# A dt projection ordered by input slices, and a shorter softplus series, in a Mamba-2 and MLP kernel

**Trace summary.** One profiled execution on the slowest core, in us unless ns is written; L12 is line 12 of the kernel. 1 busy time (PEld: TensorE's weight loads), 2 busy tenths in 40 slices (PEclk: granted clock), 3 DMA queues, 4 the chain that ended last, 5 costly groups with the idle time before them and its releaser, 6 DMA issues.

```text
span 1822.4 us, 32928 instructions
## 1 busy us (share of the span) xinstructions
PE 1764.4 (97%) x10359; PEld 1480.5 (81%) x10359; DVE 1393.5 (76%) x1505; ACT 1127.3 (62%) x2125; POOL 721.7 (40%) x696
## 2 busy tenths in 40 slices
PE   5999999999999999999999999999999999799998
PEld 4788788888888788878888888888887888678877
DVE  6788868886888868886888688877888688874444
ACT  2788638873788458854887378837885488432221
POOL 1266215641456135522653156414661256223310
PEclk8999999999999999999999999999999999799999
DMA  4332113320333023311331123202330233102201
GB/s 142 103 111 104 58 35 105 113 81 6 109 101 116 8 69 121 98 40 51 104 121 58 35 90 111 98 6 86 110 115 17 74 99 107 47 16 78 80 19 41
DMA packets 58054, 140.42 MB, mean 77 GB/s; under 512 B 7120, under 2 KB 18672, under 8 KB 49840
## 3 DMA queue, kind: packets, MB, share of 16 engines
q1 hardware_dynamic: 58032, 140.13, 23.3%
HBM read 137.49 MB, written 2.62 MB: 77 GB/s over the span
## 4 chain that ended last, share of the span: by engine, by line
PE 76%; issue 11%; DVE 7%; POOL 4%; ACT 1%; DMA 0%; DVEq 0%; POOLq 0%; SPq 0%; ACTq 0%
PE pz L432 7%; PE pz L434 7%; PE pz L433 7%; PE px L432 7%; PE px L434 7%; PE px L433 7%; PE pd L508 6%; PE pw L518 4%; PE pw L497 4%; PE pd L531 4%; PE pd L533 4%; PE pd L532 4%; PE pw L488 3%; DVE ysum L1091 2%; DVE u L980 1%
## 5 line engine op out<-in xcount | busy, mean ns | idle before, releaser
L763 ACT ACTIVATE L<-Ab,a_col 128x128 f32<-128x128 f32 x1024 | 306.9, 389 | 13.4 <-POOL a_col L1383 5.7
L980 DVE SCALAR_TENSOR_TENSOR u<-px,convx,u 128x1022 f32<-128x1022 f32 (+2 forms) x216 | 276.2, 1279 | 26.1 <-DVE u L980 10.0
L432 PE MATMUL pz<-hT_hi,wz_hi 128*128 128x512 f32 (+1 forms) x664 | 272.6, 411 | 0.9 <-DVE u L980 0.9
L432 PE MATMUL px<-hT_hi,wx_hi 128*128 128x512 f32 (+1 forms) x664 | 267.5, 403 | 0.9 <-DVE u L980 0.8
L434 PE MATMUL px<-hT_hi,wx_lo 128*128 128x512 f32 (+1 forms) x664 | 261.0, 393 | 0.0
L434 PE MATMUL pz<-hT_hi,wz_lo 128*128 128x512 f32 (+1 forms) x664 | 260.8, 393 | 0.0
L433 PE MATMUL pz<-hT_lo,wz_hi 128*128 128x512 f32 (+1 forms) x664 | 259.7, 391 | 0.0
L433 PE MATMUL px<-hT_lo,wx_hi 128*128 128x512 f32 (+1 forms) x664 | 259.0, 390 | 0.0
L1016 DVE TENSOR_TENSOR L<-L,G 128x1024 f32<-128x1024 f32 x128 | 168.5, 1355 | 89.8 <-ACT L L775 89.8
L531 PE MATMUL pd<-wo_hi,y_hi 128*128 128x512 f32 x512 | 205.1, 401 | 4.1 <-DVE y_lo L1079 4.1
L294 POOL TENSOR_TENSOR xsd<-xs,w_st 128x384 f32<-128x384 f32 x126 | 102.0, 831 | 252.7 <-DVE xs L1022 252.7
(11 more groups left out here) (166 smaller groups left out, 3654.2 us busy)
## 6 DMA issues: line engine op xcount, KB each, us to landing
Ab<-acum_scr SPq DMA_DIRECT2D x64, 1024.0 KB, 4.7
wx_raw<-in_wpair SPq DMA_DIRECT2D x73, 256.0 KB, 3.0
wz_raw<-in_wpair SPq DMA_DIRECT2D x73, 256.0 KB, 3.1
wo_raw<-in_wo SPq DMA_DIRECT2D x64, 256.0 KB, 2.6
wx_raw<-in_w1T SPq DMA_DIRECT2D x10, 256.0 KB, 2.9
wz_raw<-in_w3T SPq DMA_DIRECT2D x10, 256.0 KB, 2.9
wo_raw<-in_w2T SPq DMA_DIRECT2D x10, 256.0 KB, 3.0
y<-in_hT SPq DMA_DIRECT2D x4, 512.0 KB, 6.5
```

What stands on the lines that cost most here:

```text
L432: e.matmul(ps[0:rows, b, :], w_hi[:, k, 0:rows], hT_hi[:, k, t], start=(k == 0), stop=False)
L763: a = e.activation(L[:, h, c, :], Ab[:, h, c * P:(c + 1) * P], ACT.Relu, bias=a_col[:, c, h:h + 1], scale=-1.0)
L980: e.scalar_tensor_tensor(u3[:, :, back:LEN], ps[:, :, 0:LEN - back], w(TAPS - 1 - back), u3[:, :, back:LEN], ALU.mult, ALU.add).then_inc(s ...
```

**Old kernel.**

- time, median of 3 runs: 1825.15 us (1824.9 to 1825.88)
- the profiled execution's own time: 1824.19 us
- its span in the profile: 1822.4 us
- TensorE busy: 1764.4 us, 97%
- VectorE busy: 1393.5 us, 76%
- ScalarE busy: 1127.3 us, 62%
- GpSimd busy: 721.7 us, 40%
- the six steps of line 1136: 8.46 us

**Reference program.**

```python
zxbcdt = hidden_states @ in_proj_w.T
gate = zxbcdt[..., :DIN]
xBC = zxbcdt[..., DIN:DIN + CONV_DIM]
dt = zxbcdt[..., DIN + CONV_DIM:]
...
A = -jnp.exp(A_log)
dt = jax.nn.softplus(dt + dt_bias)
...
xs = x * dt[..., None]
Adt = A[None, None, :] * dt
...
Ac = jnp.transpose(chunk(Adt), (0, 3, 1, 2))
A_cumsum = jnp.cumsum(Ac, axis=-1)
```

**Modification.** The dt projection passes its own order of steps: for each slice of the input, batch 0 and then batch 1. The wait for a slice is still made at batch 0 of that slice. The series for the logarithm has five fitted coefficients instead of the seven of the exact series, so two passes over the tile less, and the number of softplus steps falls from 15 to 13.

```diff
-        NSP = 15
+        ATANH = (0.3333333951321416, 0.19999355623542417, 0.14310103703406146, 0.10699280244049751, 0.12196954129740635)
+        NSP = 13
...
-            project(po, y_hi[:, 0, 0:KH, :], y_lo[:, 0, 0:KH, :], before=split_wait).then_inc(pe_dt, 1)
+            project(po, y_hi[:, 0, 0:KH, :], y_lo[:, 0, 0:KH, :], steps=[(b, k) for k in range(KH) for b in range(BATCH)],
+                    before=split_wait).then_inc(pe_dt, 1)
...
-            step(e.tensor_scalar(t7, t5, 1.0 / (15 * 16.0 ** 7), None, ALU.mult))
-            for k in (6, 5, 4, 3, 2, 1):
-                step(e.scalar_tensor_tensor(t7, t7, 1.0 / ((2 * k + 1) * 16.0 ** k), t5, ALU.add, ALU.mult))
+            step(e.tensor_scalar(t7, t5, ATANH[4] / 16.0 ** 5, None, ALU.mult))
+            for k in (4, 3, 2, 1):
+                step(e.scalar_tensor_tensor(t7, t7, ATANH[k - 1] / 16.0 ** k, t5, ALU.add, ALU.mult))
```

**Predicted.** The prediction took the first 47 us as one serial chain of TensorE's dt projection and VectorE's softplus. Savings of 2.5 us (series) and 1.1 us (order) sum to 3.6 us, giving 1821.5 us, range 1820.3 to 1822.9 us.

**Outcome.** Change in run time: -0.3%.

The changed kernel takes 1820.22 us, the median of 10 runs (1817.34 to 1821.95), against 1825.14 us for the kernel before (10 runs, 1824.47 to 1826.26). That is 4.9 us by the medians; the ratio is 0.997, with a 95% interval of 0.996 to 0.998. The forecast was 1821.5 us with a range of 1820.3 to 1822.9 us: the direction is right, the gain was put too small, and the measured median lies 0.08 us outside the range, far less than the spread of the ten runs. The profiled execution took 1820.41 us, with a span of 1818.6 us.

A forecast was written before the change was run, and what follows sets the result against it.

The forecast's parts named there:

- every microsecond of the start counts one for one: First 47 us, a serial chain: later TensorE work is dense, so time saved here shortens the whole kernel equally.
- Two steps less, 2.5 us: Softplus series on VectorE: two steps go, each 1.24 us plus about 0.02 us between two, saving 2.5 us.
- One step of the series still pays for GpSimd's pass: Softplus series on VectorE: the step that pays for GpSimd's pass over a weight tile will still be there.
- The new order, put at 1.1 us: dt projection on TensorE, slice by slice: gains 0.8 us, or 1.4 us if the fast level comes sooner; taken as 1.1.
- The cap: Softplus start: VectorE's own parameter pass ends at 15.36 us, limiting the new order's gain to 1.4 us.
- The clock after the softplus: Transposes, prefix sums or thin stretch near the end: shifted clock changes lengthen them and eat the gain, 1825.5 us.
- nothing else of the kernel is touched: Rest of the 1825 us, outside the startup chain: the change was taken to leave it as it was.

**Why the prediction was right in its mechanism and too small in its size.**

**The main cause is the startup chain, shortened in two places, and the dense part behind it absorbs nothing.** The changed kernel does its dt projection slice by slice of the input and has two softplus steps less. The changed kernel took 1820.22 us against 1825.14. With the order of the dt projection changed alone it took 1822.49 us, and with the shorter series alone 1822.29 us, both against 1824.47: 2.0 and 2.2 us, 4.2 us together. In all eight traces the dense part of the kernel, from the copy of a_tok to the last transposes of the last group, lasted between 1503.01 and 1503.12 us, so what the startup saved arrived at the end of that part in full. The claim that every microsecond of the start counts one for one was right up to there.

**Two steps less, 2.5 us: right.** The forecast took two vector passes of 1.24 us and the gaps between them. The softplus steps, up to the first convolution tap, last 21.53 to 21.58 us in the four traces with the long series and 19.01 to 19.03 us in the four with the short one: 2.5 us.

**One step of the series still pays for GpSimd's pass: right.** In both first traces one step of the series took 2.17 us and each of the others 1.22 to 1.23 us. An earlier delay stayed as well, though another pass paid it. In the kernel before, the tensor-scalar pass after the squaring took 1.68 us while GpSimd worked on a weight tile until 25.21 us. In the changed kernel GpSimd's pass ran from 20.61 to 22.24 us, the tensor-scalar took 0.69 us, and the squaring ahead of it, on two inputs, took 2.21 us instead of 1.23. The sum is the same: 2.9 us each time. The Trainium skill, in "SBUF — State Buffer", section "SBUF: two separate sides", describes an exclusive lock on a port pair that VectorE and GpSimd share, held for a whole instruction. The trace agrees for these passes: the tensor-scalar took 0.69 us with GpSimd idle and 1.68 us beside it, and the delayed passes ended 0.6 us (the tensor-scalar) and 1.1 us (the squaring) after GpSimd's pass did.

**The new order, put at 1.1 us: mis-sized, 1.7 us.** This is the step that failed. The forecast let TensorE run at 0.43 us a matmul until about 12.9 us, because that was so in the one trace of before, had the last dt matmul end near 15.7 us, and got 0.8 us. It capped the gain at 1.4 us by VectorE's own parameter pass, for the case that the fast level came sooner, and took a value between the two. With the new order the fast level started at 10.23 us in the changed kernel, 10.59 us with the order alone, and 10.77 and 12.47 us in two more traces; with the old order it started at 13.29, 13.30, 13.92 and 15.25 us. The means are 11.0 and 13.9 us. In every trace with the old order TensorE paused for the second slice, until 10.0 to 10.5 us; with the new order it worked through from 7.2 us with at most 0.3 us of pause. That the missing pause brings the fast level forward fits all eight traces, but no run changed the pause alone. The last dt matmul started at 13.91 to 15.04 us. The softplus started at 15.09, 15.33, 15.48 and 15.55 us with the new order and at 16.79, 16.80, 16.94 and 17.82 us with the old: means of 15.36 and 17.09 us, a difference of 1.7 us. The cap was the right idea, since in three of the four traces VectorE comes to the softplus out of that pass without waiting for TensorE. But it was worked out against 16.79 us, the earliest start of the old order, and that start is not fixed: in one execution of the kernel before it is 1.0 us later.

**The clock after the softplus: only named as a danger, it moved both ways.** In the two first profiles the changed kernel gained another 0.9 us between the end of the softplus and the copy of a_tok (8.74 to 7.87 us), because TensorE came back to 2.4 GHz earlier in its transposes and prefix sums, and lost 1.4 us in front of the MLP, where six matmuls and some transposes ran at 1.2 GHz. Neither is tied to the change. A second execution of the kernel before had 7.87 us from the end of the softplus to that copy, and a second one of the changed kernel 8.58 us; and in front of the MLP the second execution of the kernel before ran the first matmuls of the MLP 0.43 us apart as well. That the stretch behind the softplus is a matter of the clock is shown by filling TensorE's 10.8 us wait in the kernel before with 44 unused matmuls: the granted clock stayed full, the stretch fell to 6.99 us, and the kernel took 1822.84 us against 1824.47, a difference at the edge of its interval. The Trainium skill, in "TensorE: Matmul & The Clock Gate", section "What's actually happening", says that the clock gate's monitor does not start anew with the kernel, so that the point of transition varies from one run to the next, by ±500 ns. The traces agree that it varies, but by more: the kernel before reached the fast level at 13.29 us in one execution and at 15.25 us in the next, and the changed kernel at 10.23 and 12.47 us.

**What stays open.** The order and the series are worth 1.7 + 2.5 = 4.2 us by the traces, and 4.2 us by the two kernels that have one of them; the measured difference is 4.9 us. With 4.2 us the sum would have given 1820.9 us, inside the range. The other 0.7 us is inside the intervals, and as far as it is real it lies in what the forecast held fixed when it said that nothing else of the kernel is touched: the last 272 us vary by 3.2 us between the traces (270.4 to 273.6). The ten runs of the changed kernel are not one cluster. Three took 1817.34 to 1817.88 us, at a mean granted clock of 0.993, and the other seven 1819.61 to 1821.95 us, at 0.990 to 0.992; the median of the seven, picked after the fact, is 1820.87 us, 4.3 us below the kernel before. Eight of the 32 runs of the kernels with one or both parts of the change lie 2.0 to 2.9 us below the median of their kernel. None of the 41 runs of the kernel before in the two comparisons does, the lowest being 1.0 us below, and the 31 with a recorded clock show 0.990 or 0.991. So the shifted start seems to let some executions pass with less time at the low level. One trace caught such an execution, that of the order alone: it gained 1.6 to 1.9 us between the last group's last transposes and the MLP. Why, and how often, was not settled. Filling the wait in front of the MLP removed its low stretch from the trace but left 4.3 us of spread and a median 4.75 us below the kernel before, no more than the changed kernel's 4.92 us, so that place is not what spreads the runs.

**The range and the chances.** A range of 1820.3 to 1822.9 us left 1.2 us below the expected time, with two clock-dependent stretches on the path that move by about a microsecond each and an end part that moved by up to 3.2 us over the traces. The measured median missed it by 0.08 us, so on which side of the bound it fell was chance; that the gain was put too small was not. The chance of 0.47 for a gain over 0.2% was too even: at 4.2 us, 0.23%, the likelier side was faster.

**What to carry to other kernels.**

Here a saving on a serial startup chain in front of a dense TensorE stage arrived whole at the end of that stage; cut the span at a few fixed events and check that the dense part has the same length. Matmuls whose input is ready while TensorE waits are worth moving forward for their own time, and in these traces the fast level came earlier as well. Ask too what the next engine is doing meanwhile, as VectorE's own pass capped the gain here. One profile shows the clock's changes at places that the next execution need not repeat, so a sum that rests on such a place needs a range as wide as the spread of the stretches that depend on it.

**What the runs showed of the hardware that was not expected.**

The place where TensorE's matmuls become fast moved by about 2 us between two executions of the same kernel (13.29 and 15.25 us with the old order, 10.23 and 12.47 us with the new one). Unused matmuls in a 10.8 us wait kept the granted clock at 1.00 for the work after the wait, where it was 0.67 without them, and cut that work's stretch from 8.74 to 6.99 us; the kernel took 1822.84 us against 1824.47 (ratio 0.9991, interval up to 1.0). A squaring pass of VectorE with two inputs took 2.21 us instead of 1.23 when it began while GpSimd was in its own pass, and GpSimd's pass took 2.24 us instead of 1.63 when VectorE's had begun first. Runs of one kernel can fall into groups by the clock: three of ten runs of the changed kernel were 2.3 to 2.9 us below the median, at a mean granted clock of 0.993 instead of 0.990 to 0.992.
